# Half of each image's corners added through TensorE and ScalarE, statistics placed between tiles, and the first deformable loads issued earlier

## The chip, the core and the metric

One NeuronCore of one Trainium2 chip runs the whole program in one launch. The metric is device time in microseconds (us), the median of several executions.

## What is computed

Input `x` has shape 8 x 32 x 128 x 128 in float32. Four layers follow each other, each on the instance-normalised image and each added to its input:

```python
x = x + _L0_conv_ref(_gn(x), ...)   # depthwise 3x3 with weights made from the means
x = x + _L1_conv_ref(_gn(x), ...)   # offsets from a 3x3 conv, clipped to [-1, 1], then a deformable 3x3 conv
x = x + _L2_conv_ref(_gn(x), ...)   # Haar transform, depthwise + 1x1, 3x3 conv, exact Gelu, inverse Haar
x = x + _L3_conv_ref(_gn(x), ...)   # sign of the image, 3x3 conv with sign weights, PReLU, 1x1 skip
```

`_gn` with 32 groups on 32 channels takes mean and variance of each image and channel over all 128 x 128 pixels. In the third layer the inverse Haar transform gives four pixels (the corners of a 2 x 2 cell) from each cell:

```python
t = jax.nn.gelu(t, approximate=False)
ll2, ch2, cv2, cd2 = [jnp.swapaxes(t[:, :, k], -1, -2) for k in range(4)]
return _haar_idwt(ll2, ch2, cv2, cd2)
```

## The kernel before

Four images of 32 channels fill the 128 partitions, so the batch is two groups (`g`), done one after the other. The group's images stay in SBUF as `X` for all four layers; everything else shares one buffer, `arena`, cut anew for each phase. Each engine has its own program, and semaphores join them; `hold` is a wait that holds up the engine's queue at that place. The order on each queue is written out by hand.

**Second layer, offsets (lines 543 to 611 on SP, 1436 to 1575 on VectorE).** 16 tiles of 8 rows. Each gives offset products that ScalarE and VectorE split into bfloat16 terms, which SP stores to DRAM: `store_halves` (`offset_halves`), `store_splits` (`offset_splits` and `product_splits`), besides the image and its differences (`store_images`, to `padded_images`). Behind the last store SP stores the last image rows, waits until all has landed, and only then loads.

**Second layer, products (lines 613 to 646, 814 to 820, 1190 to 1253, 1592 to 1606).** Again 16 tiles; for each of 4 images (a unit) SP loads the splits (`load`s of `st`, every second unit), 9 pieces of the shifted images (`load_images`) and 6 coefficient tiles (`load_coefficients`). Per tile TensorE spreads splits into PSUM (L1198, `sel`) and sums products (L1224, `wq`), VectorE makes 48 products (L1603), POOL 24 (L819), through a ring of 8 buffers `A` and 6 coefficient buffers `cf`. ScalarE copies each unit's sum (L977).

**Third layer (lines 1259 to 1295 on TensorE, 1628 to 1689 on VectorE).** Per image 4 tiles of the first conv (`products2(0, ...)`, `conv1T`), then 4 of the second (`products2(1, ...)`, `conv2T`). A conv tile is four PSUM banks of 3 matmuls. VectorE makes the outputs (`outputs2`, L1641 to L1647) from them, ScalarE copies one bank (L997) and makes two Gelus per second-conv tile (L1011). `corners_of(n - 1)` is issued by TensorE in the middle of tile `n`: two `idwt` matmuls (L1288), one for each parity of the column pair, each with its own bank and the four corners in four blocks of 32 partitions. VectorE adds the blocks into `X`, 4 additions of 32 x 512 for each parity (L1685):

```python
for par in range(2):
    ve.wait_ge(idwt_ready, 4 + 2 * e + par + 1)
    for k in range(4):
        dst = xs[:, k // 2, par, k % 2]
        last = nc.vector.tensor_tensor(
            dst, banks(4 + 2 * u + par)[C * k:C * k + C, :].rearrange("p (h t) -> p h t", t=T2),
            dst, ALU.add)
    last.then_inc(x2_done, 1)
```

Elements that lie side by side in such a view are 4 pixels, 16 bytes, apart in `X`. Behind the last tile of the last image VectorE takes 32 statistics of `X` (`image_stats`, L1324) and their aggregate (L1391), on which the fourth layer depends.

## Time and profile before

| what | value |
|---|---|
| median of 3 runs | 4081.46 us (4080.74 to 4097.63) |
| profiled execution, its own time | 4081.07 us |
| span of the profiled execution | 4079.0 us |
| busy: TensorE, VectorE, POOL, ScalarE | 87%, 77%, 53%, 17% |
| offset phase of group 2, end of its last VectorE product | 2412.6 us |
| product phase of group 2 | 2421 to 3491 us |
| third layer of group 2 | 3495 to 3951 us |

PE is TensorE (matmuls), PEld its weight loads, DVE VectorE, ACT ScalarE, POOL GpSimd and SP the queue that issues DMAs. Times are from the start of the span. The profile shows one execution with its instructions; a float32 matmul shows as two instructions. A busy share is an average over phases with different limits, so each place is read by itself.

### The profile page before, as it was taken

The numbers are of one execution on the slowest core, as the hardware profiler recorded it, in microseconds if no ns is written. First come the engines' busy times: TensorE is split into PE (matmuls) and PEld (weight loads), VectorE is DVE, ScalarE is ACT, GpSimd is POOL, SyncE is SP. The second block draws the span as 40 slices with busy tenths as digits, with TensorE's granted clock in tenths as the row PEclk, the third lists the DMA queues.
The fourth block names the chain that finished last, engine by engine and source line by source line (L and its number), as shares of the span: only waits on it lengthen the run. The fifth ranks groups of instructions, "written<-read, shape, count | busy, mean of one in ns | idle before, by whom it ended". The sixth has DMA issues, their size and how long they took to land. (4 is left out here: it accounts for less than half of the span.)

```text
span 4079.0 us, 74104 instructions
## 1 busy us (share of the span) xinstructions
PE 3535.1 (87%) x24952; PEld 1089.9 (27%) x24952; DVE 3151.9 (77%) x3171; ACT 677.7 (17%) x747; POOL 2182.0 (53%) x1159
## 2 busy tenths in 40 slices
PE   4775899999999968996777749999999999599949
PEld 2232122222222223442222212222222222244423
DVE  5878788888888866777466868888888888477764
ACT  1365000000000021111424630000000000211114
POOL 3373677878777742220015627777877877322100
PEclk8987899999999989998888869999999999799979
DMA  5887999999999952000877869999999999401016
GB/s 162 210 315 262 299 318 312 309 317 316 310 316 311 320 180 62 24 24 0 231 218 217 327 240 315 312 308 306 314 318 315 313 308 314 148 24 30 6 41 184
DMA packets 294435, 933.69 MB, mean 229 GB/s; under 512 B 47323, under 2 KB 80163, under 8 KB 292259
## 3 DMA queue, kind: packets, MB, share of 16 engines
q1 hardware_dynamic: 293440, 931.38, 71.9%
q8 instruction: 88, 1.44, 0.1%
q10 hardware_dynamic: 864, 0.54, 0.0%
q14 instruction: 43, 0.33, 0.0%
HBM read 742.92 MB, written 153.41 MB: 220 GB/s over the span
## 5 line engine op out<-in xcount | busy, mean ns | idle before, releaser
L1603 DVE SCALAR_TENSOR_TENSOR arena<-ps,arena 128x1024 f32<-128x1024 f32 x1536 | 1789.8, 1216 | 284.4 <-PE ps L1198 221.6
L819 POOL TENSOR_TENSOR arena<-arena 128x1024 f32<-128x1024 f32 x768 | 1664.8, 2189 | 568.6 <-DMA arena<-padded_images 286.8
L1224 PE MATMUL ps<-arena,wq 128*32 128x512 f32 (+1 forms) x10752 | 1317.6, 601 | 0.0
L1198 PE MATMUL ps<-arena,sel 108*128 108x512 bf16 (+1 forms) x3072 | 840.5, 384 | 54.8 <-DMA arena<-product_splits 34.1
L1198 PEld LDWEIGHTS ps<-arena,sel 108*128 108x128 bf16 (+1 forms) x3072 | 205.5, 97 | 956.2 <-DVE arena L1603 562.4
L1224 PEld LDWEIGHTS ps<-arena,wq 128*32 128x32 f32 (+1 forms) x10752 | 272.1, 109 | 674.0 <-issue 621.6
L1269 PE MATMUL ps<-arena,conv1T 128*128 128x512 f32 x768 | 352.7, 621 | 106.0 <-POOL arena L474 83.4
L977 ACT ACTIVATE arena<-ps 128x512 f32<-128x512 f32 x128 | 76.6, 598 | 2070.0 <-PE ps L1224 2070.0
L1269 PE MATMUL ps<-arena,conv2T 128*128 128x512 f32 x768 | 334.8, 592 | 0.0
L469 POOL TENSOR_TENSOR arena<-arena 128x576 f32<-128x576 f32 x32 | 46.3, 1448 | 538.1 <-DVE arena L469 441.2
L1685 DVE TENSOR_TENSOR X<-ps,X 32x512 f32<-32x512 f32 x256 | 274.2, 1071 | 4.4
L785 POOL TENSOR_TENSOR X<-arena 128x1024 f32<-128x1024 f32 x32 | 77.7, 2428 | 322.4 <-DVE arena L1515 322.4
L1269 PEld LDWEIGHTS ps<-arena,conv1T 128*128 128x128 f32 x768 | 151.8, 200 | 306.2 <-issue 278.6
L1157 PE MATMUL ps<-arena,woffT 32*32 32x512 f32 x4608 | 187.2, 672 | 35.4 <-ACT arena L918 25.3
L1141 PE MATMUL ps<-arena,w0S 96*32 96x512 f32 x1536 | 181.5, 627 | 20.3 <-issue 18.2
L1269 PEld LDWEIGHTS ps<-arena,conv2T 128*128 128x128 f32 x768 | 145.9, 190 | 183.7 <-issue 183.7
L1168 PE MATMUL ps<-arena,swap 128*128 128x512 bf16 x192 | 71.5, 530 | 124.0 <-DVE arena L1538 124.0
L1324 DVE BATCH_NORM_STATS2 bnst<-X 128x6 f32<-128x512 f32 (+1 forms) x256 | 161.7, 678 | 15.9 <-DMA X<-in_x_dram 14.2
L1309 PE MATMUL ps<-arena,w3S 96*32 96x512 bf16 x2304 | 142.3, 392 | 34.5 <-DMA arena<-arena 30.5
L1710 DVE SCALAR_TENSOR_TENSOR arena<-arena,vec 128x1024 f32<-128x1024 f32 x32 | 41.1, 1283 | 153.5 <-ACT arena L1043 124.6
L801 POOL TENSOR_TENSOR arena<-arena 128x1188 f32<-128x1188 f32 x32 | 86.3, 2698 | 107.0 <-DMA padded_images<-arena 95.2
L1641 DVE TENSOR_TENSOR arena<-arena,ps 128x512 f32<-128x512 f32 x64 | 43.8, 684 | 106.8 <-PE ps L1269 104.0
(179 smaller groups left out, 2395.8 us busy)
## 6 DMA issues: line engine op xcount, KB each, us to landing
arena<-offset_halves SPq DMA_DIRECT2D x768, 512.0 KB, 7.4
arena<-padded_images SPq DMA_DIRECT2D x1024, 164.8 KB, 5.6
padded_images<-arena SPq DMA_DIRECT2D x128, 528.0 KB, 5.5
arena<-padded_images SPq DMA_DIRECT2D x128, 494.2 KB, 6.3
arena<-in_x_dram SPq DMA_DIRECT2D x88, 384.0 KB, 9.2
arena<-arena SPq DMA_DIRECT2D x64, 438.4 KB, 7.5
offset_splits<-arena SPq DMA_DIRECT2D x32, 768.0 KB, 4.0
arena<-corners SPq DMA_DIRECT2D x128, 148.5 KB, 2.9
```

The source lines that it names most:

```text
L785: po.tensor_tensor(X[:, PADR + i * R0:PADR + (i + 1) * R0, :], y[u], r[u], ALU.add).then_inc(x0_done, 1)
L801: po.tensor_tensor(E[u], flat[:, at + LW:at + LW + EROWS * LW], flat[:, at:at + EROWS * LW], ALU.subtract).then_inc(diff_step, 1)
L819: po.tensor_tensor(A[x % NA], cf[t % NCF], window(1 + kind, b, tap), ALU.mult)\
L1141: last = nc.tensor.matmul(rows(banks(2 * (i % 4) + h)[C * b:C * b + C]), w0S[0:3 * C, b, ky, :], stk0[i % NSTK][0:3 * C, b, at:at + R1, :] ...
L1157: last = nc.tensor.matmul(rows(banks(b)[C * j:C * j + C]), woffT[lo:lo + C, t, :], xq[x][lo:lo + C, a:a + 4, 1 + t % 3:1 + t % 3 + W], sta ...
L1198: last = nc.tensor.matmul(banks(2 * (n % RING) + h), sel[0:k_rows, tap, b % GP, :], st[kind][e][0:k_rows, PX1 * h:PX1 * h + PX1], start=Tr ...
L1224: last = nc.tensor.matmul(rows(banks(6 + b % 2))[C * q:C * q + C], weights, source, start=of_unit < 2, stop=of_unit >= NITEMS // GB - 2)
L1269: last = nc.tensor.matmul(banks(k).rearrange("p (h t) -> p h t", t=T2), weights[:, y, k, :], source[:, k, ds(y, R2) if conv == 0 else ds(R ...
L1309: nc.tensor.matmul(rows(banks(2 * h + n)[C * b:C * b + C]), w3S[0:3 * C, term, ky, :], sgnk[i % NSGN][b][0:3 * C, at + ky:at + ky + 4, 0:W ...
L1324: nc.vector.bn_stats(bnst[:, ds(c, 1), :].rearrange("p a b -> p (a b)"), X[:, ds(c * 4 + PADR, 4), :].rearrange("p h w -> p (h w)")).then_ ...
L1603: stt(out=A[x % NA], in0=rows(banks(2 * (n % RING), 2)), scalar=0.0, in1=window(1 + kind, b, tap), op0=ALU.max, op1=ALU.mult).then_inc(dve ...
L1685: last = nc.vector.tensor_tensor(dst, banks(4 + 2 * u + par)[C * k:C * k + C, :].rearrange("p (h t) -> p h t", t=T2), dst, ALU.add)
```

## The change

- Columns of parity 1: behind the `idwt` matmul, which leaves its bank open, TensorE adds the old pixels of `X` to the four blocks with four 32 x 32 identity matmuls (`ident32`); ScalarE then copies the four blocks into `X` (4 copies of 32 x 512, `x2_copied`). VectorE keeps the additions of parity 0 and passes `x2_done` on for parity 1. This holds for all tiles of all images; in ScalarE's queue the copies of tile `n - 1` stand between the bank copy and the Gelus of tile `n`.
- Last image: the 8 statistics of a tile's rows follow that tile's additions in VectorE's queue, in place of 32 at the end.
- SP: splits and images of the first unit of the first tile are loaded ahead of the stores of the last two tiles, the six coefficient tiles behind the last store. `cf` moves to another place in `arena`, so that it does not overlap buffers whose stores are out. POOL, ScalarE and VectorE (at its third product) get waits for the stores whose buffers they overwrite, TensorE waits for less before its first spread.
- Loops over images on TensorE and ScalarE, and SP's first tile, are written out.

```diff
@@ -216,8 +216,10 @@
...
-        A = [take(R0, W) for _ in range(NA)]
+
+        A = [take(R0, W) for _ in range(3)]
         cf = [take(R0, W) for _ in range(NCF)]
+        A += [take(R0, W) for _ in range(3, NA)]
         accs = [take(PX1) for _ in range(GB)]
...
@@ -481,6 +484,11 @@
...
+        def corner_pixels(b, n, par, k):
+            xs = X[C * b:C * b + C, n * 2 * R2 + PADR:(n + 1) * 2 * R2 + PADR, :]\
+                .rearrange("p (h a) (t q x) -> p a q x h t", a=2, q=2, x=2)
+            return xs[:, k // 2, par, k % 2]
...
@@ -627,22 +612,60 @@
...
-                with sy.Fori(0, N0) as i:
+                def load_splits(i, c, e):
+                    hold(sy, spread, TILE_VE * c + UNIT_VE * GP * (e + 1))
...
+                    if i == N0 - 1:
+                        for k, tile in ((2, E[1]), (3, F[1])):
+                            n = LW if k == 2 else LW - 1
+                            sy.dma_start(img_d[k, :, (H + 1) * LW:(H + 1) * LW + n], tile[:, R0 * LW:R0 * LW + n])\
+                              .then_inc(last_rows_stored, 16)
+                        hold(sy, last_rows_stored, 16 * 2 * (g + 1))
+                        for u in range(2):
+                            hold(sy, imgs_stored[u], IMG0 * (1 + N0 // 2 * (g + 1)))
+                        hold(sy, off_conv, 2 + N0 * (g + 1))
+                        for k in range(2):
+                            hold(sy, stk_stored[k][0], STK0 * (1 + N0 // 2 * g + 2))
+                        load_splits(0, g * N0, 0)
+                        load_images(0, g * N0, 0)
+                    if i:
+                        store_halves(i - 1)
+                    if i < N0:
+                        store_splits(0, i)
+                    if i:
+                        store_splits(1, i - 1)
+                for u in range(2):
+                    hold(sy, halves_stored[u], HLV0 * (1 + N0 // 2 * (g + 1)))
+                for s in range(STEPS):
+                    load_coefficients(0, g * N0, 0, s)
+                for u in range(2):
+                    for k in range(2):
+                        hold(sy, stk_stored[k][u], STK0 * (1 + N0 // 2 * (g + 1)))
...
+                def load_tile(i, begun=0):
                     c = g * N0 + i
-                    for b in range(GB):
+                    for b in range(begun, GB):
...
+                            load_splits(i, c, b // GP)
                         load_coefficients(i, c, b, 0)
                         load_images(i, c, b)
                         for s in range(1, STEPS):
...
+                load_tile(0, 1)
+                with sy.Fori(1, N0) as i:
+                    load_tile(i)
...
@@ -806,6 +829,9 @@
                         po.tensor_tensor(F[u][:, 0:EROWS * LW - 1], E[u][:, 1:EROWS * LW], E[u][:, 0:EROWS * LW - 1],
                                          ALU.subtract).then_inc(diffs_ready, 1)
 
+                for u in range(2):
+                    for k in range(2):
+                        hold(po, stk_stored[k][u], STK0 * (1 + N0 // 2 * (g + 1)))
                 with po.Fori(0, N0) as i:
                     c = g * N0 + i
                     for t in range(TILE_STEPS):
@@ -1017,13 +1042,25 @@
...
-                second_conv(g * GB)
-                with ac.Fori(1, GB) as b:
+                for b in range(GB):
...
+                    if b:
+                        with ac.Fori(0, N2 // 2) as j:
+                            for u in range(2):
+                                first_bank(0, bq, 2 * j + u, u)
+                    for n in range(N2 + 1):
+                        if n < N2:
+                            first_bank(1, bq, n, n % 2)
+                        if n:
+                            u = (n - 1) % 2
+                            hold(ac, idwt_ready, 4 + 2 * (N2 * bq + n - 1) + 2)
+                            for k in range(4):
+                                last = ac.activation(corner_pixels(b, n - 1, 1, k),
+                                                     banks(5 + 2 * u)[C * k:C * k + C].rearrange("p (h t) -> p h t", t=T2),
+                                                     ACT.Copy)
+                            last.then_inc(x2_copied, 1)
+                        if n < N2:
+                            gelus(bq, n, n % 2)
...
@@ -1183,7 +1220,8 @@
                 swap_offsets(N0 - 1, 1)
 
 
-                hold(pe, lo_ready[1], 1 + N0 * (g + 1))
+                hold(pe, off_biased, 2 + N0 * (g + 1))
+                hold(pe, lo_ready[0], 1 + N0 * (g + 1))
 
                 def spread_coefs(c, t, k, n):
 
@@ -1238,6 +1276,8 @@
                     c = g * N0 + i
                     n = 0
                     for t in range(TILE_STEPS):
+                        if first and t == 1:
+                            hold(pe, lo_ready[1], 1 + N0 * (g + 1))
                         for k, (who, _, _) in enumerate(step_products(t)):
                             if who == "ve":
                                 spread_coefs(c, t, k, n)
@@ -1285,8 +1325,15 @@
                         for par in range(2):
                             pe.wait_ge(gel_ready, 4 + 2 * e + par + 1)
                             pe.wait_ge(x2_done, 2 * e + par + 1)
-                            nc.tensor.matmul(banks(4 + 2 * u + par), idwt[:, :, :].rearrange("p a c -> p (a c)"),
-                                             gel[u][par], start=True, stop=True).then_inc(idwt_ready, 1)
+                            bank, copied = banks(4 + 2 * u + par), par == 1
+                            last = nc.tensor.matmul(bank, idwt[:, :, :].rearrange("p a c -> p (a c)"), gel[u][par],
+                                                    start=True, stop=not copied)
+                            if copied:
+                                for k in range(4):
+                                    last = nc.tensor.matmul(bank[C * k:C * k + C].rearrange("p (h t) -> p h t", t=T2),
+                                                            ident32[C * b:C * b + C, :], corner_pixels(b, n, par, k),
+                                                            start=False, stop=True)
+                            last.then_inc(idwt_ready, 1)
...
@@ -1596,6 +1643,11 @@
...
+                            if first and x == 3:
+                                for u in range(2):
+                                    hold(ve, halves_stored[u], HLV0 * (1 + N0 // 2 * (g + 1)))
+                                    hold(ve, stk_stored[0][u], STK0 * (1 + N0 // 2 * (g + 1)))
+                                hold(ve, stk_stored[1][0], STK0 * (1 + N0 // 2 * (g + 1)))
...
@@ -1676,20 +1728,24 @@
...
                             for par in range(2):
+                                if par == 1:
+                                    hold(ve, x2_done, 4 + 2 * e + 1)
+                                    hold(ve, x2_copied, N2 * bq + n)
+                                    ve.sem_inc(x2_done, 1)
+                                    continue
                                 ve.wait_ge(idwt_ready, 4 + 2 * e + par + 1)
...
+                                    dst = corner_pixels(b, n - 1, par, k)
                                     last = nc.vector.tensor_tensor(
                                         dst, banks(4 + 2 * u + par)[C * k:C * k + C, :].rearrange("p (h t) -> p h t", t=T2),
                                         dst, ALU.add)
                                 last.then_inc(x2_done, 1)
-
-                hold(ve, x2_done, 4 + 2 * N2 * GB * (g + 1))
-                with ve.Fori(0, HW // BANK) as n:
-                    image_stats(n)
+                            if b == GB - 1:
+                                hold(ve, x2_done, 4 + 2 * e + 2)
+                                for c in range(8 * (n - 1), 8 * n):
+                                    image_stats(c)
+
...
```

ScalarE gets the same four lines ahead of its loop of unit copies as POOL, with `ac` in place of `po`. `load_splits` holds the three split loads that stood in the loop before, unchanged; `gelus` the two Gelus of `second_conv`.

SP around the end of the offset phase (group 1). Destination and source stand on both sides of the arrow. Before, the last three stores and the first load:

```order
L577 DMA product_splits<-arena 192x1x512 [waits lo_ready1]
L584 DMA offset_halves<-arena 256x1x512 [waits halves_multiplied]
L577 DMA offset_splits<-arena 768x1x512 [waits lo_ready0]
L577 DMA product_splits<-arena 192x1x512 [waits lo_ready1]
L584 DMA offset_halves<-arena 256x1x512 [waits halves_multiplied]
L577 DMA product_splits<-arena 192x1x512 [waits lo_ready1]
L600 DMA padded_images<-arena 128x132
L600 DMA padded_images<-arena 128x131
L630 UNCONDITIONAL_BRANCH [waits last_rows_stored,imgs_stored0,imgs_stored1,halves_stored0,stk_stored00,stk_stored10,halves_stored1,stk_stored01,stk_stored11]
L630 ISA
L639 ISA [waits spread]
L639 DMA arena<-offset_splits 36x1x1024
```

With the change, the same stretch:

```order
L632 DMA padded_images<-arena 128x131
L620 DMA arena<-offset_splits 36x1x1024 [waits last_rows_stored,imgs_stored0,imgs_stored1,off_conv,stk_stored00,stk_stored10,spread]
L620 DMA arena<-offset_splits 72x1x1024
L620 DMA arena<-product_splits 36x1024
L600 DMA arena<-padded_images 96x1x1318 [waits prod_summed]
L604 DMA arena<-padded_images 32x1318 x8
L592 DMA offset_halves<-arena 256x1x512 [waits halves_multiplied]
L585 DMA offset_splits<-arena 768x1x512 [waits lo_ready0]
L585 DMA product_splits<-arena 192x1x512 [waits lo_ready1]
L592 DMA offset_halves<-arena 256x1x512 [waits halves_multiplied]
L585 DMA product_splits<-arena 192x1x512 [waits lo_ready1]
L612 DMA arena<-offset_halves 128x1x1024 [waits halves_stored0,halves_stored1,pool_prod]
```

The split and image loads stand ahead of the stores that belong to the last tiles; the first coefficient load (L612) follows right behind the last store.

TensorE, second conv of one image, one tile before:

```order
L1292 REGISTER_ALU
L1269 MATMUL ps<-arena,conv2T 128x512 x3
L1267 REGISTER_ALU
L1269 MATMUL ps<-arena,conv2T 128x512 x3
L1286 ISA
L1287 REGISTER_ALU
L1288 MATMUL ps<-arena,idwt 128x512
L1286 REGISTER_ALU
L1287 REGISTER_ALU
L1288 MATMUL ps<-arena,idwt 128x512
```

and with the change two tiles:

```order
L1309 MATMUL ps<-arena,conv2T 128x512 x18
L1329 MATMUL ps<-arena,idwt 128x512 x2
L1333 MATMUL ps<-X,ident 32x512 x4
L1309 MATMUL ps<-arena,conv2T 128x512 x12
L1329 MATMUL ps<-arena,idwt 128x512 x2
```

Each pair of `idwt` matmuls is followed by four of 32 x 512 that read `X` (two instructions each in a profile).

VectorE, last image of a group, from the outputs of its last tile, before:

```order
L1641 TENSOR_TENSOR arena<-arena,ps 128x512
L1642 TENSOR_TENSOR arena<-arena,ps 128x512
L1645 TENSOR_TENSOR arena<-arena,ps 128x16x32
L1647 TENSOR_TENSOR arena<-arena,ps 128x16x32
L1685 TENSOR_TENSOR X<-ps,X 32x16x32 x16
L1691 UNCONDITIONAL_BRANCH
L1691 ISA
L1324 ISA
L1324 BN_STATS bnst<-X 128x6
L1691 REGISTER_ALU
L1691 COMPARE_AND_BRANCH
```

With the change, from the end of tile 2's outputs:

```order
L1697 TENSOR_TENSOR arena<-arena,ps 128x16x32
L1699 TENSOR_TENSOR arena<-arena,ps 128x16x32
L1740 TENSOR_TENSOR X<-ps,X 32x16x32 x4
L1371 BN_STATS bnst<-X 128x6 x8
L1693 TENSOR_TENSOR arena<-arena,ps 128x512
L1694 TENSOR_TENSOR arena<-arena,ps 128x512
L1697 TENSOR_TENSOR arena<-arena,ps 128x16x32
L1699 TENSOR_TENSOR arena<-arena,ps 128x16x32
L1740 TENSOR_TENSOR X<-ps,X 32x16x32 x4
L1371 BN_STATS bnst<-X 128x6 x8
L1740 TENSOR_TENSOR X<-ps,X 32x16x32 x4
L1371 BN_STATS bnst<-X 128x6 x8
L1438 BN_AGGR mv<-bnst 128x2
```

The 16 additions in one piece have become 4 and 4, and of the 32 statistics (a loop of one before) 16 stand behind the last outputs.

## Rows read from the trace of the kernel before

**Rows 1.** Page: busy time of each engine, share of the span, instructions

```profile
PE 3535.1 (87%) x24952; PEld 1089.9 (27%) x24952; DVE 3151.9 (77%) x3171; ACT 677.7 (17%) x747; POOL 2182.0 (53%) x1159
```

**Rows 2.** Stretch of one image, third layer: busy by engine, granted clock, DMA

```profile
3642.94:3739.07 96.13, 91.83 (x209) 39.76 (x209) 73.16 (x80) 10.55 (x16) 23.57 (x16) 0.98 0.09 25
```

**Rows 3.** TensorE's timeline, third layer: start, length, instructions, idle before and releaser

```profile
3798.29 10.46 PE L1269 MATMUL ps<-arena,conv2T 128*128 128x512 f32 x24
3808.59 1.88 PE L1288 MATMUL ps<-arena,idwt 128*128 128x512 f32 x4
3810.30 5.31 PE L1269 MATMUL ps<-arena,conv2T 128*128 128x512 f32 x12
3816.04 2.30 PE L1288 MATMUL ps<-arena,idwt 128*128 128x512 f32 x4 [0.42 <-ACT arena L1011]
3818.17 13.12 PE L1269 MATMUL ps<-arena,conv1T 128*128 128x512 f32 x30
3835.12 31.66 PE L1269 MATMUL ps<-arena,conv1T 128*128 128x512 f32 x66 [3.83 <-DVE arena L1642]
3866.62 15.61 PE L1269 MATMUL ps<-arena,conv2T 128*128 128x512 f32 x36
```

**Rows 4.** VectorE's timeline over the same seam between two images

```profile
3816.37 17.38 DVE L1685 TENSOR_TENSOR X<-ps,X 32x512 f32<-32x512 f32 x16
3833.79 0.69 DVE L1641 TENSOR_TENSOR arena<-arena,ps 128x512 f32<-128x512 f32 x1
```

**Rows 5.** VectorE's timeline at the end of the third layer

```profile
3913.89 17.14 DVE L1685 TENSOR_TENSOR X<-ps,X 32x512 f32<-32x512 f32 x16
...
3931.49 19.08 DVE L1324 BATCH_NORM_STATS2 bnst<-X  x32 [0.47 <-DVE X L1685]
```

**Rows 6.** Timelines, start of the products in group 1: VectorE, POOL, ScalarE

```profile
406.87 1.23 DVE L1538 TENSOR_TENSOR arena<-ps,arena 128x1024 bf16<-128x1024 f32 x1 [1.09 <-ACT arena L939]
425.82 4.62 DVE L1603 SCALAR_TENSOR_TENSOR arena<-ps,arena 128x1024 f32<-128x1024 f32 x4 [17.73 <-DMA arena<-padded_images]
...
426.06 8.58 POOL L819 TENSOR_TENSOR arena<-arena 128x1024 f32<-128x1024 f32 x4 [67.35 <-DMA arena<-padded_images]
...
492.69 0.60 ACT L977 ACTIVATE arena<-ps 128x512 f32<-128x512 f32 x1 [13.80 <-PE ps L1224]
```

**Rows 7.** SP's timeline there: start and length of issues

```profile
385.66 0.54 SPq L577 DMA_DIRECT2D product_splits<-arena  x1
391.05 0.53 SPq L584 DMA_DIRECT2D offset_halves<-arena  x1
...
408.13 0.54 SPq L577 DMA_DIRECT2D product_splits<-arena  x1
...
415.05 0.61 SPq L627 DMA_DIRECT2D arena<-offset_halves  x1
...
416.87 5.59 SPq L619 DMA_DIRECT2D arena<-padded_images  x8
```

**Rows 8.** Groups by line: count | busy us, mean ns; then one line's range

```profile
L1685 DVE TENSOR_TENSOR X<-ps,X 32x512 f32<-32x512 f32 x256 | 274.2, 1071 | 4.4
L977 ACT ACTIVATE arena<-ps 128x512 f32<-128x512 f32 x128 | 76.6, 598 | 2070.0 <-PE ps L1224 2070.0
...
L989 ACT ACTIVATE arena<-X,nmr,rstd x32: 821/827/854, 1485.3 to 3544.6; 128x256 f32<-128x256 f32 x32
```

**Rows 9.** TensorE's timeline, products: bursts of spreads and sums

```profile
431.56 1.04 PE L1198 MATMUL ps<-arena,sel 108*128 108x512 bf16 x4
432.52 1.06 PE L1224 MATMUL ps<-arena,wq 128*32 128x512 f32 x8
433.52 1.14 PE L1198 MATMUL ps<-arena,sel 108*128 108x512 bf16 x4
```

**Rows 10.** Issue to landing, 400 to 440 us: last store; coefficient loads of L627

```profile
product_splits<-arena SPq DMA_DIRECT2D x1, 192.0 KB, 2.3
...
DMA to landing us min/median/max: 4.3/8.7/10.6
```

More of the change, by code:

```diff
@@ L334, in build @@
         x2_done = sem("x2_done")
+        x2_copied = sem("x2_copied")
         l3_step = sem("l3_step")
@@ new lines, in _ @@
+                store_images(0)
+                store_images(1)
+                for i in range(N0 + 1):
+                    if i + 2 < N0:
+                        store_images(i + 2)
+                    if i == N0 - 1:
[17 more added lines that the diff above has]
+                        store_splits(1, i - 1)
@@ L969, in _ @@
                 zmid()
+                for u in range(2):
+                    for k in range(2):
+                        hold(ac, stk_stored[k][u], STK0 * (1 + N0 // 2 * (g + 1)))
                 with ac.Fori(0, N0) as i:
@@ L1273, in products2 @@
                     return last
-                with pe.Fori(0, GB) as b:
+                for b in range(GB):
                     bq = g * GB + b
```

66 lines of the change are left out of this document (16 added, 50 removed).

## Prediction

> **What bounds the kernel now.** I read the page first: TensorE is busy for 87% of the span [rows 1], so the question at every place is whether TensorE waits there. The stretches of the third layer (the one with the corners, one period per image) say where it does not: of 96.13 us per image TensorE is busy for 91.83, VectorE for 73.16, at a granted clock of 0.98 [rows 2]. TensorE's own timeline shows the period from inside [rows 3]. A float32 matmul of 512 columns is two instructions, and 24 of them take 10.30 us from start to start (3798.29 to 3808.59), so one costs 0.429 us. A second-conv tile is 24 of these plus 4 of `idwt`, 12.01 us. At the seam between two images 16 instructions take 7.87 us (3810.30 to 3818.17) in place of 6.87, since the last two `idwt` matmuls wait for Gelu: 1.0 us. Then, after 30 instructions of the next image, TensorE stands still for VectorE's L1642. VectorE's timeline says why [rows 4]: behind the last tile come 16 corner additions in one piece, 17.38 us, and only then the outputs for which TensorE waits. After the stall the first instructions are slow: 66 take 31.5 us (3835.12 to 3866.62) where 66 x 0.429 is 28.3. The whole first conv with the stall takes 48.45 us for 96 instructions worth 41.2, so this seam costs 7.2; the period of rows 2 holds 208 instructions (89.2 us), and 96.13 less 89.2 less the 1.0 above leaves 5.9 for an ordinary seam. With three seams per group of images: 5.9 + 5.9 + 7.2 = 19.0 us.
>
> At the end of the last image no TensorE work is left: VectorE does 17.14 us of additions, then 32 statistics in 19.08, and the aggregate follows [rows 5]. From 3913.89 to 3950.57 that is 36.7 us, all of it on the path.
>
> The third place is the change from offsets to products in the second layer. The last product of that phase on VectorE ends at 408.10, and its next instruction starts at 425.82, POOL's at 426.06 [rows 6]; both waited for image loads, which SP issued only after all stores: last store at 408.13, first coefficient load 415.05, eight of the nine image loads from 416.87 on [rows 7]. The first tile then ends at 492.69 [rows 6].
>
> **Removed, added, moved, part by part** (all per group; there are two).
>
> (a) Additions. Of 8 corner additions per tile VectorE keeps 4 and loses 4 x 1.07 us [rows 8]. Inside the second conv this buys nothing, TensorE is the bound there. At a seam VectorE has 8 additions left, 8.7 us in place of 17.4; its outputs come at 3825 or so instead of 3833.8, while TensorE's 30 instructions last until 3831. The stall goes, and with it the slow restart: -19.0 us. What is late next is TensorE itself.
>
> (b) Statistics of the last image move between its tiles. One costs 19.08/32 = 0.596 us [rows 5], 8 per tile 4.8. VectorE then has per tile 4 outputs at 0.60, 4 additions at 1.09 and 8 statistics: 2.4 + 4.4 + 4.8 = 11.6 us, under TensorE's 12.0 or more. Behind the last outputs remain 4 + 4 additions and 16 statistics (two tiles): 8.7 + 9.5 = 18.2, with waits 18.5, against 36.7: -18.2 us.
>
> (c) ScalarE gets 4 copies per tile, PSUM to X. A contiguous 128x512 copy takes 0.598 us [rows 8]; X is written with 16 bytes from one element to the next, and ScalarE's strided read of 256 such elements takes 0.827 [rows 8], so a copy lies between 0.6 and 1.5 us, four between 2.4 and 6. ScalarE has one bank copy and two Gelus per tile otherwise, 2 us of 12. The Gelus now queue behind the copies, but TensorE needs them only 5 us into the next tile. Cost 0, also at 6 us; the cover is TensorE's tile. VectorE waits for the copies before it counts the tile as done; at the very end its own 13 us of additions and statistics cover that wait.
>
> (d) TensorE gets 4 identity matmuls per tile, 8 instructions of 32 rows by 32 columns, one column group each. The nearest row is a burst of 8 instructions in four column groups, `wq` 128x32: 432.52 to the next burst at 433.52, 1.00 us, both changes of shape included, for 8 x 0.429 = 3.43 us of work, so the four groups run beside each other [rows 9]. Call this cost c per tile. It lies on the path in 12 tiles of the first three images and 3 of the last: 15c. What no row shows is a moving operand with 16 bytes between elements. The low end is c = 1.0. The high end: VectorE's addition on such elements takes 1.07 us against 0.69 for a contiguous one [rows 4, 8], ScalarE's 256 strided elements cost more than 512 contiguous ones; so an instruction may take twice its 0.43, and the four groups may stop overlapping because they read the same 32 partitions: 8 x 0.86 + 0.14 = 7.0 us. I take 1.0: TensorE's float32 instruction takes 0.83 ns per element, slower than its bfloat16 one (4 instructions of 512 columns in 0.96 us [rows 9], 0.47 ns with the change of shape), so it has time for one access per element, and rows 9 are the same four-group pattern: +15.0 us.
>
> TensorE: Matmul & The Clock Gate (the Trainium skill, section "Measured speedup vs the span model") gives 3.07x, not 4x, for four row tiles; by that c would be 3.43/3.07 + 0.14, about 1.26 as an estimate, and the sum 4 us less gain per group. I go by the row.
>
> (e) Loads of the first deformable tile. SP issues the splits and images of the first unit before the stores of the last two tiles. SP has room: its queue there holds one store after another with gaps [rows 7]; the loads take it some 13 us (408.67 to 422.46, less one coefficient load of 1 us). Issued behind the store of 385.66 they end at 399, so the store of 391.05 goes late by 8 us, and nobody waits for it but the final check. After the last store at 408.13 + 0.54 SP issues the six coefficient loads (kept until all halves are stored), the first at about 409.2. These loads landed after 4.3 to 10.6 us [rows 10]; the queue is empty now, so 4.3, and POOL starts at 413.6 instead of 426.06. VectorE is ahead, its first product at 408.2; the sums on TensorE wait for POOL. The rest of the tile ran at TensorE's pace (about 66 us from 425.8 to 492.7) and moves along: -12.0 us. Bounds: landing 10.6 gives -6; POOL cannot start before the last store has landed, 2.3 us after its issue [rows 10], at about 411.5 with its check, which gives -14. New waits on POOL, ScalarE and VectorE's third product lie before 413.6. Moving the coefficient buffers costs no time.
>
> Sum per group: -19.0 - 18.2 + 15.0 - 12.0 = -34.2; two groups -68.4. The profiled execution took 4081.07 us, 2 us of it outside its span; that makes 4012.7. The median of the runs shown is 4081.46, so I say 4013.
>
> **Rivals.** The break-even is c = 49.2/15 = 3.3 us.
> 1. *Strided reads at half rate, groups still beside each other*: c = 2 x 0.86 + 0.14 = 1.9. For it speak rows 8 (both other engines lose on this pattern), against it the slow float32 rate. 15 x 0.9 x 2 = +27: 4040 us. Advanced Engine Details and Errata (the Trainium skill, section "SBUF Cachelines") says that each access to a new 16-byte line costs, unless two fall into one line; that speaks against this change, and its outcome is this rival or the third. Rows 8 agree for VectorE and ScalarE; no row shows it on TensorE.
> 2. *Groups one after another at full rate*: c = 3.43 + 0.14 = 3.6, 2.6 more: 15 x 2.6 x 2 = +78, 4091 us, no change that can be measured. Rows 9 speak against it, for contiguous data.
> 3. *Both at once, slower*: four strided streams from the same 32 partitions, c = 7.0: 15 x 6 x 2 = +180, 4193 us. TensorE would still be the only bound, with 19 us per tile. Slower by over 0.5% from c = 3.9 on.
> 4. *The loads gain nothing*: the early reads delay the last stores, or the second unit's images decide the tile (their issue waits for POOL's first product). Then -44: 4037 us.
>
> **How the numbers follow.** My forecast has 0.46, the rivals in order 0.20, 0.16, 0.12 and 0.06. A measurement of this kernel tells about 0.5%, 20 us, from no change. Faster by more: 0.46 + 0.20 + 0.06 = 0.72; within it: rival 2, 0.16; slower by more: rival 3, 0.12. The range takes in the forecast with (e) at its better bound and 8 us for the terms' spread, 4001, up to rival 2 with a few us, 4095; it leaves out rival 3 and tails, under 0.2. The cases of gain alone would lie between 4001 and 4048.
>
> **What would show it.** Right: second-conv tiles 13.0 us from one `idwt` to the next with 36 instructions; no TensorE wait for VectorE after the seam, image period about 94; from the last outputs to the aggregate under 20 us; POOL's first product of the deformable stage within 6 us of the last store. Wrong: identity instructions of 0.86 us or one after another at 0.43, or a tile over 14 us; a Gelu or a copy in front of `idwt` as releaser; POOL still starting 17 us after the offset phase; VectorE late in the last image, so that the tiles there run longer than in the others.

## The result, and the profile after

The changed kernel takes 4059.75 us (median of 6, 4049.86 to 4063.42) against 4090.49 for the kernel before, measured beside it (median of 6, 4080.74 to 4098.02): ratio 0.992, 95% interval 0.990 to 0.994, 31 to 32 us faster. The profiled execution took 4058.73 us, span 4056.9. The forecast was 4013 us, faster by 68 us, so the direction held and under half of the size came.

TensorE is busier for a shorter span:

```profile
PE 3579.8 (88%) x25180; PEld 1089.6 (27%) x25208; DVE 3021.4 (74%) x3043; ACT 807.1 (20%) x869; POOL 2180.3 (54%) x1159
```

**One image of the third layer.** The window of one image in the changed kernel, start to start of `conv2T`, as in [rows 2]:

```profile
core 0: us, PE busy (x) PEld busy (x) DVE busy (x) ACT busy (x) POOL busy (x), PEclk, DMA share, GB/s
1668.54:1767.08 98.54, 98.10 (x241) 39.66 (x240) 56.08 (x64) 27.86 (x32) 23.57 (x16) 1.00 0.09 25
```

The stall has gone (98.10 of 98.54 us are busy, at full granted clock) and VectorE has lost 17 us of work, yet the image takes 98.54 us where it took 96.13. TensorE's timeline over the same image says why:

```profile
1698.11 1.88 PE L1329 MATMUL ps<-arena,idwt 128*128 128x512 f32 x4
1699.92 1.98 PE L1333 MATMUL ps<-X,ident 32*32 32x512 f32 x8
1701.83 10.57 PE L1309 MATMUL ps<-arena,conv2T 128*128 128x512 f32 x24
1712.23 1.88 PE L1329 MATMUL ps<-arena,idwt 128*128 128x512 f32 x4
...
1722.81 1.13 PE L1329 MATMUL ps<-arena,idwt 128*128 128x512 f32 x2 [0.44 <-ACT arena L1036]
1723.87 1.98 PE L1333 MATMUL ps<-X,ident 32*32 32x512 f32 x8
1725.78 41.47 PE L1309 MATMUL ps<-arena,conv1T 128*128 128x512 f32 x96
1767.08 3.17 PE L1309 MATMUL ps<-arena,conv2T 128*128 128x512 f32 x7
```

Read the starts. From `idwt` to `idwt` a tile takes 14.12 us (1698.11 to 1712.23) against 12.01 [rows 3]: the price c of one set (the 8 identity instructions of a tile) is 2.11 us. The set itself holds TensorE for 1.91 us (1699.92 to 1701.83); the two changes of shape add 0.1 us each to `idwt` (1.81 in place of 1.71) and to the conv (10.40 in place of 10.30). Behind the seam (the step from one image to the next) the 96 instructions of the first conv run in one piece, 41.3 us (1725.78 to 1767.08), with no wait for VectorE and no slow restart. (At one of the six seams of this profile, that behind group 1's first image, the granted clock fell for one short stretch, 0.51 over 1625.5 to 1629.0 us, and the 96 instructions took 43.0 us in place of 41.3.)

**End of the last image.** VectorE's timeline from the last output on:

```profile
3907.81 0.69 DVE L1699 TENSOR_TENSOR arena<-arena,ps 128x512 f32<-128x512 f32 x1 [1.71 <-PE ps L1309]
3908.53 4.31 DVE L1740 TENSOR_TENSOR X<-ps,X 32x512 f32<-32x512 f32 x4
3913.30 4.84 DVE L1371 BATCH_NORM_STATS2 bnst<-X 128x6 f32<-128x512 f32 x8 [0.46 <-DVEq L1735]
3918.18 4.25 DVE L1740 TENSOR_TENSOR X<-ps,X 32x512 f32<-32x512 f32 x4
3922.89 4.84 DVE L1371 BATCH_NORM_STATS2 bnst<-X 128x6 f32<-128x512 f32 x8 [0.46 <-DVEq L1735]
3927.88 1.02 DVE L1438 BATCH_NORM_AGGREGATE mv<-bnst 128x2 f32<-128x192 f32 x1
```

From 3908.53 to the last statistic's end at 3927.73 are 19.2 us, against 36.7 [rows 5].

**Groups of instructions.** Count, busy us and mean ns of the three that share the corners now:

```profile
L1058 ACT ACTIVATE X<-ps 32x512 f32<-32x512 f32 x128 | 138.4, 1081 | 162.2 <-PE ps L1333 161.0
L1740 DVE TENSOR_TENSOR X<-ps,X 32x512 f32<-32x512 f32 x128 | 137.3, 1073 | 4.0 <-DVEq L1735 2.1
L1333 PE MATMUL ps<-X,ident 32*32 32x512 f32 x256 | 63.3, 1067 | 0.0
```

An identity instruction takes 1067 ns although 8 of them follow each other in 1.91 us: four overlap. ScalarE's copy costs 1081 ns where a contiguous one of four times the partitions takes 598 [rows 8]. TensorE waits for ScalarE's Gelus no longer than before: 1.9 us in all in the third layer of group 2, 1.7 before.

**Start of the products.** SP's, VectorE's, POOL's and ScalarE's timelines in group 1:

```profile
396.11 5.04 SPq L604 DMA_DIRECT2D arena<-padded_images  x8
...
410.98 0.54 SPq L585 DMA_DIRECT2D product_splits<-arena  x1
411.77 7.38 SPq L612 DMA_DIRECT2D arena<-offset_halves  x7
...
410.87 4.61 DVE L1655 SCALAR_TENSOR_TENSOR arena<-ps,arena 128x1024 f32<-128x1024 f32 x4
...
416.18 8.57 POOL L845 TENSOR_TENSOR arena<-arena 128x1024 f32<-128x1024 f32 x4 [54.60 <-DMA arena<-offset_halves]
...
483.82 0.60 ACT L1006 ACTIVATE arena<-ps 128x512 f32<-128x512 f32 x1 [13.80 <-PE ps L1262]
```

In this execution the offset phase ends at 410.95 (2.85 us later than before). POOL starts 5.2 us behind it in place of 18.0 [rows 6], and the first tile's last copy stands 72.9 us behind it in place of 84.6: 11.7 us earlier, and 11.8 in group 2.

**Layer by layer.** The statistics' aggregate ends each layer, so the differences of its starts (L1391 before, L1438 after) give the time of a layer of each group:

| us | layer 2, group 1 / 2 | layer 3, group 1 / 2 |
|---|---|---|
| before | 1285.3 / 1292.0 | 458.1 / 457.7 |
| after | 1285.1 / 1278.0 | 455.7 / 453.8 |

Two things stand out. Layer 3 gives 3 us, not 22. Layer 2 gives nothing in group 1, though its first tile ended 11.7 us earlier: its product tiles took 66.8, 69.3, 65.6, 66.3 and 69.7 us before they settled at 65.6. The waits between 545 and 760 us say for what; the first line is the kernel before, the second the change (us in total, times, longest):

```profile
POOL arena L819 <- DMA arena<-padded_images: 12.3, 5, 3.4
```
```profile
POOL arena L845 <- DMA arena<-padded_images: 28.5, 9, 6.8
```

### The profile page after: what moved, and what is told of

It is laid out like the page before. It is cut to its first block and busy times, and to the rows that moved or that the text cites. A ratio compares the mean times of both kernels' runs of the same rounds, so it can differ in the third digit from the quotient of the medians.

```text
span 4056.9 us, 73880 instructions
## 1 busy us (share of the span) xinstructions
PE 3579.8 (88%) x25180; PEld 1089.6 (27%) x25208; DVE 3021.4 (74%) x3043; ACT 807.1 (20%) x869; POOL 2180.3 (54%) x1159
## 5 line engine op out<-in xcount | busy, mean ns | idle before, releaser
L1309 PE MATMUL ps<-arena,conv1T 128*128 128x512 f32 x768 | 342.0, 607 | 83.7 <-POOL arena L477 83.7
L472 POOL TENSOR_TENSOR arena<-arena 128x576 f32<-128x576 f32 x32 | 46.3, 1446 | 554.2 <-DVE arena L472 457.3
L1205 PE MATMUL ps<-arena,swap 128*128 128x512 bf16 x164 | 61.6, 527 | 137.2 <-DVE arena L1585 136.7
L1371 DVE BATCH_NORM_STATS2 bnst<-X 128x6 f32<-128x512 f32 (+1 forms) x256 | 162.3, 679 | 19.2 <-DMA X<-in_x_dram 14.8
L1058 ACT ACTIVATE X<-ps 32x512 f32<-32x512 f32 x128 | 138.4, 1081 | 162.2 <-PE ps L1333 161.0
```

Of the source, the lines that this page charges most:

```text
L1058: last = ac.activation(corner_pixels(b, n - 1, 1, k), banks(5 + 2 * u)[C * k:C * k + C].rearrange("p (h t) -> p h t", t=T2), ACT.Copy)
L1205: last = nc.tensor.matmul(banks(6 + h), swap[:, :], split[0][t][u][:, BANK * h:BANK * h + BANK], start=t == 0, stop=t == 2)
L1309: last = nc.tensor.matmul(banks(k).rearrange("p (h t) -> p h t", t=T2), weights[:, y, k, :], source[:, k, ds(y, R2) if conv == 0 else ds(R ...
L1371: nc.vector.bn_stats(bnst[:, ds(c, 1), :].rearrange("p a b -> p (a b)"), X[:, ds(c * 4 + PADR, 4), :].rearrange("p h w -> p (h w)")).then_ ...
```

## The experiments

My theory after this reading: c is 2.1 us because the moving operand's elements stand 16 bytes apart, everything else came as forecast, and the slow tiles of group 1 are that execution's. Rivals: the price is that of the 32 x 32 shape or its weights; the identity sets buy what they cost, so that a half of the seams' gain is missing; the earlier loads are given back, because the DMA engines are full in this phase.

### What an identity set costs by its pattern

```diff
+                            pattern = (("s4", "s1", "s4_one", "s1_one"), ("s2", "s8", "s4_flat", "s4_twice"))[g][b]
+                            one = pattern[-4:] == "_one"
...
+                                    if pattern[:2] != "s4" or pattern == "s4_flat":
+                                        step = {"s1": 1, "s2": 2, "s8": 8, "s4": 4}[pattern[:2]]
...
+                                    if one:
+                                        dstb = 0
+                                    if pattern == "s4_twice":
+                                        times = 2
```

`step` is the distance between elements in numbers of 4 bytes; `dstb = 0` sends all four matmuls into the same 32 PSUM partitions, one column group, in place of four. In every image but the first this version leaves out the right corner addition, so only its times are of use.

> The identity matmuls of each image read X in another pattern (what is added is then not the corner, except in the first image): group 1: first image as in the change (16 bytes from element to element, four column groups), second contiguous, third 16 bytes but all four into one column group, fourth contiguous in one column group. Group 2: 8 bytes; 32 bytes; 16 bytes as one flat row of 512 in place of 16 x 32; 16 bytes with each matmul issued twice. Theory (the distance between elements halves the rate of reading): second-conv tiles of 14.1 us with 16 bytes, 13.0 to 13.2 contiguous, 14.1 also flat and at 32 bytes, 16.0 when issued twice; one column group at a time 4 x as long as beside each other: 4 x 1.86 + 0.1, so 19.6 us strided and 15.6 contiguous. Rival (the price is the 32 x 32 shape, its weights or the open banks, not the distance): 14.1 us also contiguous. Rival (the groups don't run side by side, each is short for another reason): one column group costs no more than four.

TensorE's timeline, one set of each pattern, in the order 16 bytes; contiguous; 16 bytes in one column group; contiguous in one column group; 8 bytes; 32 bytes; 16 bytes in a flat row; 16 bytes twice:

```profile
1577.28 1.98 PE L1351 MATMUL ps<-X,ident 32*32 32x512 f32 x8
...
1677.49 1.06 PE L1351 MATMUL ps<-X,ident 32*32 32x512 f32 x8
...
1772.37 7.36 PE L1351 MATMUL ps<-X,ident 32*32 32x512 f32 x8
1779.65 12.95 PE L1309 MATMUL ps<-arena,conv2T 128*128 128x512 f32 x24
...
1899.43 3.62 PE L1351 MATMUL ps<-X,ident 32*32 32x512 f32 x8
...
3605.18 1.10 PE L1351 MATMUL ps<-X,ident 32*32 32x512 f32 x8
...
3700.21 2.01 PE L1351 MATMUL ps<-X,ident 32*32 32x512 f32 x8
...
3798.90 1.98 PE L1351 MATMUL ps<-X,ident 32*32 32x512 f32 x8
...
3897.44 3.80 PE L1351 MATMUL ps<-X,ident 32*32 32x512 f32 x16
```

| pattern | set, start to next start | tile |
|---|---|---|
| contiguous | 0.99 | 13.21 |
| 8 bytes | 1.03 | 13.25 |
| 16 bytes, 16 x 32 or flat | 1.91 | 14.12 |
| 32 bytes | 1.95 | 14.16 |
| contiguous, one column group | 3.55 | 15.76 |
| 16 bytes, one column group | 7.28 | 21.89 |
| 16 bytes, each twice | 3.73 | 17.42 |

Contiguous, the set takes 0.99 us and the tile 13.21, so the shape costs 1.20 in all: the forecast's 1.0 for the set and 0.2 for the changes of shape beside it. The distance costs the other 0.91. At 8 bytes TensorE reads at nearly the full rate (1.03), at 16 bytes at about half (1.91), and 32 are hardly worse than 16. Four column groups run beside each other either way (3.55 / 0.99 = 3.6 and 7.28 / 1.91 = 3.8 times as fast as one; in the set of 7.28 the granted clock was 1.00 up to 1777.60 us and 0.50 behind it, with the instructions 0.90 us apart on both sides, so the clock does not lengthen it). Both rivals of this run fall. The misses are the tiles of 21.89 and 17.42 us, expected at 19.6 and 16.0; the windows show where they come from (start to end, us, busy by engine, granted clock, DMA share, GB/s):

```profile
1772.37:1779.65 7.28, 7.28 (x9) 0.89 (x8) 0.00 (x0) 0.00 (x0) 0.00 (x0) 0.86 0.00 0
1779.65:1792.45 12.80, 12.80 (x26) 5.61 (x26) 5.57 (x6) 6.23 (x7) 0.00 (x0) 0.81 0.01 2
...
1902.98:1913.38 10.40, 10.40 (x25) 4.67 (x25) 5.56 (x6) 6.26 (x7) 0.00 (x0) 1.00 0.00 0
1934.50:1941.45 6.95, 6.95 (x13) 2.98 (x13) 2.08 (x4) 4.92 (x5) 0.00 (x0) 0.75 0.00 0
...
3901.17:3913.05 11.88, 11.88 (x29) 5.31 (x25) 5.57 (x6) 6.23 (x7) 0.00 (x0) 0.87 0.01 1
```

Behind the long sets the same 24 conv instructions take 12.80 and 11.88 us in place of 10.40, and the granted clock is down to 0.81 and 0.87: for part of these stretches TensorE ran at 1.2 GHz in place of 2.4, though it had been busy all the time, with 32 x 32 matmuls one at a time, or with sixteen of them four at a time. Behind the contiguous sets in one column group (3.55 us) it is not the same each time: 1.00 behind the first two, 0.75 behind the third, where 12 conv instructions took 6.95 us in place of 5.25 to 5.29. Behind sets of 1.91 us between tiles the clock stayed at 1.00.

### Identity sets only where they buy something

```diff
+        def by_tensor(b, n):
+            return n == N2 - 1 or b == GB - 1
...
-                            bank, copied = banks(4 + 2 * u + par), par == 1
+                            bank, copied = banks(4 + 2 * u + par), par == 1 and by_tensor(b, n)
```

> As the change, but in the first three images only the last tile's parity-1 corners go by TensorE and ScalarE; VectorE adds those of the other three tiles. 9 of 15 identity sets on the path of each group go. Theory: each is worth its 2.1 us and the seams stay free of a stall, since VectorE's 12 additions there (13 us) still end before TensorE's 30 instructions (12.9 us): 9 x 2.1 x 2 = 38 us under the change, ratio 0.983. Rival: the seams' stall comes back in part (1 to 4 us each, six seams), 15 to 30 us under the change.

Ratio 0.983 (0.981 to 0.985), as the theory has it: 9 of 15 sets gone are worth 37 us beside the change's 0.992. Layer 3 takes 435.4 and 434.2 us. The seams stay closed with 12 additions on VectorE: in group 1's third layer no second-conv or first-conv matmul behind a seam waits for VectorE.

With `n >= N2 - 2` in the same place:

> As the version with identity sets at the seams (0.9831), but for the last two tiles of each of the first three images. Theory: three more sets on the path per group, 3 x 2.1 x 2 = 12.7 us more, nothing gained, ratio 0.986. Rival: the seams of the other version still held a stall that this one removes, ratio 0.983 or less.

Ratio 0.985 (0.983 to 0.986), layer 3 442.0 and 441.9 us: three more sets per group cost 7 us there, some 2.2 to 2.5 us each, and buy nothing. The theory's price holds; the two intervals overlap, so it is the layer times that tell it from the rival.

### The loads alone, and the change without them

The change without its loads (lines cut from its difference to the change; the waits that the change had added to the other engines go too):

```diff
-        A = [take(R0, W) for _ in range(3)]
+        A = [take(R0, W) for _ in range(NA)]
         cf = [take(R0, W) for _ in range(NCF)]
-        A += [take(R0, W) for _ in range(3, NA)]
...
-                        load_splits(0, g * N0, 0)
-                        load_images(0, g * N0, 0)
```

> The change without its earlier loads, buffers and waits of the deformable stage as before. Theory: the loads are worth the 11.7 us per group by which the first product tile ends earlier, so 23 us over the change, ratio to before 0.998. Rival: the DMA engines, busy 0.96 to 1.00 of the product phase, give no more than their rate, and later tiles lose most of it again (9.5 us of it in group 1): 0 to 10 us over the change, ratio 0.993 to 0.995.

The loads alone are the change with `by_tensor` returning False and the 32 statistics in one piece again:

> The kernel before with the earlier loads alone: all corners by VectorE, statistics of the last image in one piece. Theory: 23 us under before, ratio 0.994. Rival of the DMA rate: 0 to 10 us, ratio 0.998 to 1.000.

Without the loads 0.9975 (0.996 to 0.999) beside the change's 0.992, with the loads alone 0.994 (0.992 to 0.996): 22 us and 24 us for them, from two sides, each known to some 8 to 10 us. The rival of the DMA rate, 0 to 10 us, falls. Of layer 2 there are 24 readings with the earlier loads, two in each of twelve profiles (both of the change among them): 1273.7 to 1285.1 us, mean 1277.4; four without: 1285.3 to 1292.0, mean 1287.1. That is 9.7 us per group, or 8.1 without the 1292.0, which holds slow tiles of its own (69.6 us for the third). The 1285.1 of the change's group 1 is the slowest of the 24. The change's second profile:

> The change itself once more, for its ratio beside a version of this call and for a second profile of it. Theory: the product phase of group 1, 9.5 us over that of before from its first tile's end on in the profile read, was a disturbance of that execution (DMA), so layer 2 takes about 1276 us in each group here; ratio 0.992 again. Rival: it belongs to the change (the earlier start finds the DMA engines full): 1285 us in group 1 again.

Ratio 0.992 (0.990 to 0.994) again; layer 2 takes 1281.6 and 1279.1 us, layer 3 454.8 and 452.7. Not the 1276 expected, not 1285 either. In one of the versions below (the one of ratio 0.977), with the same loads, group 1 takes 1274.0 us and its product tiles 65.6 each from the second to the last but one. So the slow tiles are no fixed part of the change; why image loads land late in some executions stays open.

### Is the seam a matter of work or of order?

All corners on VectorE again and the statistics in one piece, the loads as in the change, but the last tile's eight additions behind the outputs of the next image's first-conv tiles:

```diff
+                        for n in range(N2):
+                            first_conv(bq, n, n % 2)
+                            for k in range(2 * n, 2 * n + 2):
+                                add_corner(b - 1, N2 - 1, k // 4, k % 4)
```

> The kernel before with the earlier loads (as in the run of the loads alone, ratio 0.994) and one more edit: no identity matmuls, all corners by VectorE, but the eight additions of an image's last tile stand two by two behind the outputs of the next image's first-conv tiles. Theory: the seams' stall was a matter of order, so the same 19.0 us per group go, 38 us, with no work for TensorE: ratio 0.985, image period 90.2. Rival: the additions delay the outputs behind which they stand (VectorE has 6.9 us of outputs and factors per first-conv tile of 10.3, plus 2.2 of additions), and TensorE stalls there by 1 us or more per tile: ratio 0.988 to 0.992.

Ratio 0.985 (0.983 to 0.986), 38 us beside the loads alone (0.994), with no arithmetic moved to another engine. TensorE's timeline over an image:

```profile
3623.58 15.61 PE L1315 MATMUL ps<-arena,conv2T 128*128 128x512 f32 x36
...
3670.30 2.36 PE L1335 MATMUL ps<-arena,idwt 128*128 128x512 f32 x4 [0.21 <-ACT arena L1042]
3672.50 41.36 PE L1315 MATMUL ps<-arena,conv1T 128*128 128x512 f32 x96
3713.70 1.88 PE L1315 MATMUL ps<-arena,conv2T 128*128 128x512 f32 x4
```

The image takes 90.12 us (3623.58 to 3713.70) in place of 96.13; layer 3 falls by 18.6 and 18.3 us against the run with the loads alone (458.6 and 457.3). This is term (a) by itself: 19.0 forecast.

### The statistics without the relief, and with it

Statistics between the last image's tiles, all additions on VectorE (`by_tensor` returns False):

> Earlier loads, and the statistics of the last image between its tiles, with all additions left on VectorE. Theory: VectorE then has 15.9 us per tile in the last image against TensorE's 12.0, so the last outputs come 8 us late and 27 us of work lie behind them: 35 us in place of 36.7, a gain of under 4 us in all over the loads alone, ratio 0.993. Only with half of the additions gone do the statistics fit between the tiles. Rival: the placement alone brings most of it, 9.7 us (the statistics of two tiles) per group: ratio 0.989.

Ratio 0.993 (0.991 to 0.995), layer 3 459.0 and 456.9 us, as with the loads alone: nothing. VectorE's timeline in that last image:

```profile
3895.31 8.73 DVE L1746 TENSOR_TENSOR X<-ps,X 32x512 f32<-32x512 f32 x8
...
3909.05 0.69 DVE L1699 TENSOR_TENSOR arena<-arena,ps 128x512 f32<-128x512 f32 x1
...
3933.99 4.84 DVE L1377 BATCH_NORM_STATS2 bnst<-X 128x6 f32<-128x512 f32 x8
```

From 3878.90 us on VectorE has next to no idle time left (gaps of 0.15 us), TensorE's last `idwt` waits 8.05 us for the Gelu behind VectorE's outputs, the last outputs start at 3909.05, and 27 us follow their end at 3911.7. Moving work earlier helps only where the engine has room for it.

The change's way in the last image alone, with the other order elsewhere (`by_tensor` returns `b == GB - 1`):

> The same order of additions, and the change's way in the last image alone: parity 1 by TensorE and ScalarE there, statistics between its tiles. Three identity sets lie on the path per group (6.3 us) for 17.5 us less at the end: 11.2 x 2 = 22 us under the run with the order alone, ratio 0.979 to 0.980, and 15 us under the version with identity sets at the seams. Rival: the last image's end gains nothing, ratio as with the order alone.

Ratio 0.978 (0.977 to 0.980), layer 3 429.4 and 428.3 us: 10.6 less per group than with the order alone, 11.2 expected. Here the identity sets pay: three on the path (6.3 us) for 17.5.

And with the parity-0 additions of a tile ahead of the next tile's outputs:

```diff
+                        if b == GB - 1 and 0 < n < N2:
+                            for k in range(4):
+                                add_corner(b, n - 1, 0, k)
                         if n < N2:
                             ve.wait_ge(gel_ready, 2 * (N2 * bq + n) + 2)
                             outputs2(1, bq, n, n % 2)
```

> As the version with the other order and the change's way in the last image, and in the last image VectorE adds a tile's parity-0 corners ahead of the next tile's outputs (TensorE has them ready some 8 us before those outputs). Behind the last outputs stand then 4 additions and 16 statistics, 4.3 + 9.6 = 13.9 us with waits 14.5, in place of 19.2: 4.7 x 2 = 9 us under that version, ratio 0.976. Rival: ScalarE's copies of the last tile (behind two Gelus, idwt and the identity set) come later than VectorE needs them, or the outputs behind the additions come late: gain under 2 us, ratio 0.978.

Ratio 0.977 (0.975 to 0.978), layer 3 424.0 and 424.4 us, another 5.4 and 3.9 for 4.7 expected. (The two ratios' intervals overlap; the layer times tell the versions apart.) VectorE's end of the last image, from behind the last output to the aggregate, 14.6 us:

```profile
3844.05 4.84 DVE L1377 BATCH_NORM_STATS2 bnst<-X 128x6 f32<-128x512 f32 x8
...
3858.62 1.02 DVE L1444 BATCH_NORM_AGGREGATE mv<-bnst 128x2 f32<-128x192 f32 x1
```

### The same corners 8 bytes apart

A tile's two banks hold its upper and lower cell rows instead of the two column parities:

```diff
-            xs = X[C * b:C * b + C, n * 2 * R2 + PADR:(n + 1) * 2 * R2 + PADR, :]\
-                .rearrange("p (h a) (t q x) -> p a q x h t", a=2, q=2, x=2)
-            return xs[:, k // 2, par, k % 2]
+            top = (2 * n + par) * R2 + PADR
+            xs = X[C * b:C * b + C, top:top + R2, :].rearrange("p (h a) (w x) -> p a x h w", a=2, x=2)
+            return xs[:, k // 2, k % 2]
...
-                        ac.activation(gel[u][par].rearrange("p (h t) -> p h t", t=T2), src, ACT.Gelu)\
+                        ac.activation(gel[u].rearrange("p (h t q) -> p q h t", t=T2, q=2)[:, par], src, ACT.Gelu)\
```

> As the change, but a tile's two banks hold its upper and lower cell rows instead of the two column parities: ScalarE's Gelus write their parities side by side, and the elements that identity matmuls, copies and additions read and write in X are 8 bytes apart, 64 to a row, instead of 16 bytes and 32. Theory (from the run of the patterns: 1.03 us for the set at 8 bytes, 1.91 at 16): second-conv tiles of 13.25 in place of 14.12 us, 15 x 0.88 x 2 = 26 us under the change, and 0 to 6 us more if VectorE's additions fall from 1.07 us towards 0.69; ratio 0.984 to 0.986. Rival: two copies of the row (64 elements at 8 bytes) or the interleaved Gelus cost ScalarE or TensorE as much again: ratio 0.990 or more.

> The same layout of the banks in the fastest version so far (other order, identity sets in the last image alone, parity-0 additions ahead of the outputs, 0.9766). Theory: 3 sets on the path per group, 3 x 0.88 x 2 = 5 us, and 1.5 us per group at the end if additions get cheaper: ratio 0.975. Rival: no difference that can be measured.

On the change: ratio 0.987 (0.984 to 0.989), layer 3 440.7 and 441.1 us against 454.2 (mean of the six readings of the change and of the change without loads), so 13.3 us per group; 13.2 to 16.2 were expected (15 x 0.88, and up to 3 at the end), and the ratio lies just outside the range given, inside its interval. The groups of the three engines, and a tile of TensorE's timeline:

```profile
L1741 DVE TENSOR_TENSOR X<-ps,X 32x512 f32<-32x512 f32 x128 | 88.0, 688 | 4.0 <-DVEq L1736 2.1
L1058 ACT ACTIVATE X<-ps 32x512 f32<-32x512 f32 x128 | 79.8, 623 | 140.9 <-PE ps L1334 139.8
...
L1334 PE MATMUL ps<-X,ident 32*32 32x512 f32 x256 | 35.2, 619 | 0.0
```
```profile
1596.08 1.88 PE L1329 MATMUL ps<-arena,idwt 128*128 128x512 f32 x4
1597.89 1.10 PE L1334 MATMUL ps<-X,ident 32*32 32x512 f32 x8
1598.92 10.57 PE L1309 MATMUL ps<-arena,conv2T 128*128 128x512 f32 x24
1609.33 1.88 PE L1329 MATMUL ps<-arena,idwt 128*128 128x512 f32 x4
...
1619.06 1.98 PE L1329 MATMUL ps<-arena,idwt 128*128 128x512 f32 x4 [1.48 <-ACT arena L1036]
```

The tile is 13.25 us, VectorE's additions fall from 1073 to 688 ns and ScalarE's copies from 1081 to 623, for the same elements. The price is at the seam: both banks now need both Gelus, and `idwt` waits 1.48 us there instead of 0.44, which eats the cheaper set of that tile. What is left is 12 sets at 0.87 us and 3 us at the end: 13.4. In the fastest version so far it gives 0.975 (0.973 to 0.977), layer 3 422.6 and 423.3, 1.2 us per group less than without it, where 4 were expected. The seams account for it: there, where no set was to be saved, one takes 8.61 us instead of 7.72 (last 12 conv instructions and `idwt`), 2.7 us for three. The intervals (0.975 to 0.978 without) can't tell the two kernels apart. This is the fastest kernel of the study, 3981.47 us beside 4086.08 for the kernel before.

## Why the prediction was right or wrong

- **(a) Seams, -19.0 per group: right.** No wait for VectorE is left, and by itself the term measured 18.6 and 18.3. But (a) did not need the work moved to TensorE and ScalarE: the order of VectorE's queue gives the same with no work added.
- **(b) Statistics, -18.2: right,** 17.5 measured; two waits of 0.46 us between engine and queue stand in it. It does need the relief, as the run without it showed.
- **(c) ScalarE's copies, cost 0: right.** 1081 ns each lies inside the bounds of 0.6 to 1.5 us, and the Gelus behind them hold up nobody.
- **(d) Identity sets, c = 1.0: this is the step that failed.** I took the row of the same engine with contiguous data [rows 9], argued that a float32 instruction has time for one access per element, and put the strided rows of the other two engines [rows 8] into a rival. The trace gives c = 2.11: the set takes 1.91 us, and the same set on contiguous data takes 0.99. That I expected a moving operand with 16 bytes between elements to cost nothing is 0.91 of the 1.11 us missed; the other 0.2 are the changes of shape, which I had taken to be inside the 1.00. 15 sets x 1.11 x 2 groups = 33 us (27 and 6), nearly all of what is missing between 68 and 32 us.
- **(e) Loads, -12.0: right in mechanism and nearly in size.** 11.7 and 11.8 us at the first tile's end, 9.7 over the whole layer (8.1 without one slow reading of before), 22 to 24 us by two pairs of kernels.
- **Rival 1** (strided reads at half rate, groups beside each other, c = 1.9) is what happened. I gave it 0.20 and it deserved most of the chance. With c = 2.11 in my sum it is -68.4 + 33.3 = -35.1 us, inside the measured interval (24 to 40 us of 4090). Advanced Engine Details and Errata (the Trainium skill, section "SBUF Cachelines") wants at least two hits on each 16-byte line for full speed; the runs agree on all three engines: TensorE's set takes 1.03 us at 8 bytes, 1.91 at 16 and 1.95 at 32, VectorE's addition 688 ns at 8 and 1073 at 16, ScalarE's copy 623 and 1081.
- **Rival 2** (one group after another) is excluded by the rows of the patterns. TensorE: Matmul & The Clock Gate (the Trainium skill, section "Measured speedup vs the span model") has 3.07x for four row tiles; four column groups gave 3.6 and 3.8 here, and no run has four row tiles. **Rival 3** would have been dearer than I priced it, 9.9 us per tile instead of 7.0, for the clock falls behind such sets. **Rival 4** is excluded by the two runs of the loads.
- Of the signs given for being wrong, a tile of over 14 us appeared, and the image took 98.5 us in place of 94. Both point at (d); the signs for the other terms did not appear.

## What to carry to other kernels

Estimate a cost on a new engine from what the same access pattern does to the other engines, not from what the new engine does with contiguous data. Here 16 bytes instead of 8 cost VectorE a factor of 1.6, ScalarE 1.7 and TensorE 1.9, so the others' rows give the direction and the rough size, not a bound. Where the layout allows it, put the elements 8 bytes apart before moving the work. Before an engine is relieved of work at a seam, ask whether its queue could serve the waiting engine first; here the order gave all of that gain, and the moved work paid only in the last image, where VectorE was the path. Price what is moved onto the bounding engine in every tile against the few places where it buys something: 9 of 15 sets bought nothing and cost 37 us.

## What the runs showed of the hardware

- TensorE (float32 moving operand), VectorE and ScalarE lose at the same step: sets of 0.99, 1.03, 1.91 and 1.95 us at 4, 8, 16 and 32 bytes; additions of 688 and 1073 ns, copies of 623 and 1081 ns at 8 and 16 bytes.
- TensorE's granted clock can fall while the engine is busy without a gap: behind 7.28 us of single 32 x 32 matmuls it was 0.81, and 10.40 us of conv took 12.80; behind 3.73 us of four column groups 0.87 and 11.88; behind 3.55 us of single contiguous ones 1.00 twice and 0.75 once (12 conv instructions in 6.95 us in place of 5.25 to 5.29); behind 1.91 us of four it stayed at 1.00 between tiles, and fell at one seam of six in the profile of the change.
- The second layer, with one and the same code for it, took 1273.7 to 1285.1 us in 24 readings, with image loads landing late in single tiles. A single profile of it can hide a gain of 10 us.
